# A transformer block on one core: another order of the opening, low parts moved to GpSimd, low rows placed in pieces, one scaling moved to VectorE

### What does this kernel compute?

```python
mod = (silu(c) @ wmod).reshape(1, 6, 1, -1)      # sa, ca, ga, sb, cb, gb; |ga|, |gb| >= 0.25
h = layernorm(x) * (1 + ca) + sa
q, k, v = split(einsum('bsd,dhf->bshf', h, w_qkv) + b_qkv)
q, k = rope(q), rope(k)
scores = q @ k / sqrt(192) + alibi               # causal
x = x + ga * (softmax(scores) @ v @ w_out + b_out)
h = layernorm(x) * (1 + cb) + sb
w = sigmoid(h @ Wg + bg); w = w * (w > 0.5)
x = x + gb * sum_e w[e] * (relu(h @ W1[e] + b1[e]) @ W2[e] + b2[e])
```

### What does the change do?

In the opening only query and key block 0 of the first head is projected ahead of the value tiles; blocks 1 to 3 come at steps 0 to 2. Low parts of input blocks 1 to 3, and the low parts of the first head's queries and keys, are made by GpSimd, no longer by VectorE. The high rows are placed from step 4 on (before: 3), and the low rows in four pieces at steps 8 to 11 (before: all at step 8). In the second norm the last block is scaled by VectorE, right behind its reciprocal.

```diff
-FIRST_PROJ_AT = {(0, 2): 0, (0, 3): 1, (1, 0): 3, (1, 1): 5, (1, 2): 7, ...
+FIRST_PROJ_AT = {(0, 1): 0, (0, 2): 1, (0, 3): 2, (1, 0): 5, (1, 1): 6, (1, 2): 7, ...
-FIRST_ROPE_AT = {(0, 2): -1, (0, 3): 0}
-FIRST_LOW_AT = {(0, 0): 0, (0, 1): 1, (0, 2): 2, (0, 3): 3}
-PLACE_HIGH_AT, PLACE_LOW_AT = 3, 8
+FIRST_ROPE_AT = {(0, 1): 0, (0, 2): 1, (0, 3): 2}
+PLACE_HIGH_AT, PLACE_LOW_AT = 4, (8, 9, 10, 11)
 # VectorE
             first = Head(0, 0)
-            first_low(0)
+            dve.wait_ge(s_mod, 2)
+            link(dve.tensor_tensor(hTl[:, 0:TB], qk[:, 0:TB], hTh[:, 0:TB], ALU.subtract), "hTl")
...
             rope(first, 0, psB[:, 2, :])
-            first_low(1)
-            rope(first, 1, psB[:, 3, :])
-            first_low(2)
-            first_low(3)
...
-                    rope(first, b, psB[:, b - 2, :])
-                for g, b in at_step(FIRST_LOW_AT, step):
-                    low_block(first.plus(g), b)
+                    rope(first, b, psB[:, (b + 2) % NB, :])
 # VectorE, scale_block(b), behind the reciprocal
+                if b == NB - 1:
+                    dve.wait_ge(s_x2, X0 + XS * NB)
+                    dve.wait_ge(s_xT, b - 1)
+                    for t in range(TPB):
+                        k = TPB * b + t
+                        dve.tensor_scalar(xn2[b % 2][:, t * P:(t + 1) * P], xt[:, k, :], mv[:, k, 0:1],
+                                          rstd[:, k:k + 1], ALU.subtract, ALU.mult).then_inc(s_xv, 1)
 # GpSimd
+            for b in range(1, NB):
+                c = slice(b * TB, (b + 1) * TB)
+                pool.wait_ge(s_mod, 2 * (b + 1))
+                pool.tensor_tensor(hTl[:, c], qk[:, c], hTh[:, c], ALU.subtract).then_inc(s_xl, 1)
             for b in range(NB):
                 sum_block(first, b)
-            projection_weights_low(first.plus(1))
+                if b:
+                    parts_low(0, b - 1)
+                else:
+                    projection_weights_low(first.plus(1))
+            parts_low(0, NB - 1)
...
-            scale(3)
             split_block(3)
 # TensorE
-            for b in range(2):
-                pe.wait_ge(s_v0, mark["hTl", b])
-                project(first, b, psB[:, 2 + b, :])
+            pe.wait_ge(s_v0, mark["hTl"])
+            project(first, 0, psB[:, 2, :])
...
-                    pe.wait_ge(s_v0, mark["hTl", step // TPB])
+                    wait(pe, s_xl, step // TPB)
 # SyncE
-                if t == PLACE_LOW_AT:
-                    place_low(first, 0)
-                    place_low(first, 1)
+                if t in PLACE_LOW_AT:
+                    k = PLACE_LOW_AT.index(t)
+                    place_low(first, k // 2, (k % 2,))
```

More of the change, by code:

```diff
@@ L126 @@
 MAX_FROM, MAX_PER = 7, 3
-FIRST_PROJ_AT = {(0, 2): 0, (0, 3): 1, (1, 0): 3, (1, 1): 5, (1, 2): 7, (1, 3): 9, (2, 0): 11, (2, 1): 13, (2, 2): 15, (2, 3): 16}
+FIRST_PROJ_AT = {(0, 1): 0, (0, 2): 1, (0, 3): 2, (1, 0): 5, (1, 1): 6, (1, 2): 7, (1, 3): 9, (2, 0): 11, (2, 1): 13, (2, 2): 15, (2, 3): 16}
 FIRST_HIGH_AT = {(0, 0): 0, (0, 1): 1, (0, 2): 2, (0, 3): 3, (1, 0): 7, (1, 1): 9, (1, 2): 11, (1, 3): 13}
-FIRST_ROPE_AT = {(0, 2): -1, (0, 3): 0}
-FIRST_LOW_AT = {(0, 0): 0, (0, 1): 1, (0, 2): 2, (0, 3): 3}
-PLACE_HIGH_AT, PLACE_LOW_AT = 3, 8
+FIRST_ROPE_AT = {(0, 1): 0, (0, 2): 1, (0, 3): 2}
+PLACE_HIGH_AT, PLACE_LOW_AT = 4, (8, 9, 10, 11)
 PLACE_SECOND_AT = 14
@@ L366, in build @@
         s_xn = sem("normalised_input_turned")
+        s_xl = sem("input_block_low_by_gpsimd")
         s_mod = sem("input_block_modulated")
@@ L424, in build @@
         s_sq = sem("block_deviation")
-        s_xs = sem("block_scaled")
+        s_xs = sem("block_scaled_by_gpsimd")
+        s_xv = sem("last_block_scaled_by_vector")
         s_xT = sem("normalised_block_turned")
@@ L545, in first_scale @@
                 mark["xn", b] = n[0]
[L547 to L552, removed]
             first_stats(0)
@@ L719, in _ @@
             rope(first, 0, psB[:, 2, :])
-            first_low(1)
-            rope(first, 1, psB[:, 3, :])
-            first_low(2)
-            first_low(3)
             dve.wait_ge(s_set, POOL_MAXIMA)
-            for step in range(-1, STEPS):
+            for step in range(STEPS):
                 k = step % VR
-                if 0 <= step < NT:
+                if step < NT:
                     dve.wait_ge(s_vcopy_a, step + 1)
@@ L1037, in rotate, with parts_low @@
                 pool.tensor_tensor(qk[:, t], qk[:, t], rope_sin[:, b % 2, :], ALU.subtract).then_inc(s_qk, 1)
-            def second_low(b):
+            def parts_low(g, b):
                 t = slice(b * TB, (b + 1) * TB)
-                pool.wait_ge(s_hi, NB + b + 1)
-                pool.tensor_tensor(qk_parts[1][:, 1, t], qk[:, t], qk_parts[1][:, 0, t],
+                pool.wait_ge(s_hi, NB * g + b + 1)
+                pool.tensor_tensor(qk_parts[g][:, 1, t], qk[:, t], qk_parts[g][:, 0, t],
                                    ALU.subtract).then_inc(s_lo, 1)
@@ L1066, in _ @@
                 if b:
-                    second_low(b - 1)
-            second_low(NB - 1)
+                    parts_low(1, b - 1)
+            parts_low(1, NB - 1)
             for b in range(NB):
@@ L1304, in _ @@
                     if g == 0:
-                        pe.wait_ge(s_v0, mark["hTl", b])
-                        project(first, b, psB[:, b - 2, :])
+                        wait(pe, s_xl, b)
+                        project(first, b, psB[:, (b + 2) % NB, :])
                     else:
@@ L1378, in turn_norm @@
             def turn_norm(b):
-                pe.wait_ge(s_xs, TPB * (b + 1))
+                if b < NB - 1:
+                    pe.wait_ge(s_xs, TPB * (b + 1))
+                else:
+                    pe.wait_ge(s_xv, TPB)
                 if b:
@@ L1506, in place_high, with place_low @@
                         sp.dma_start(rows[quarter(i), k, c].bitcast(F32), hi[src, c].bitcast(F32)).then_inc(signal, 16)
-            def place_low(g, part):
+            def place_low(g, part, halves=(0, 1)):
                 k = g.par
@@ L1511, in place_low @@
                 (k0, k1), (q0, q1) = PARTS[part]
-                for i in range(2):
+                for i in halves:
                     first, second = quarter(i), quarter(2 + i)
```

### Where does the old version spend its time?

One profiled execution on the slowest core, in us unless ns is written; L12 is line 12 of the kernel. 1 busy time (PEld: TensorE's weight loads), 2 busy tenths in 40 slices (PEclk: granted clock), 3 DMA queues, 4 the chain that ended last, 5 costly groups with the idle time before them and its releaser, 6 DMA issues.

```text
span 1064.5 us, 26710 instructions
## 1 busy us (share of the span) xinstructions
PE 1007.2 (95%) x10372; PEld 793.5 (75%) x10372; DVE 915.8 (86%) x1547; ACT 791.6 (74%) x992; POOL 741.6 (70%) x620
## 2 busy tenths in 40 slices
PE   4688999999999999999999999999999988999997
PEld 2455777887778787777887778787887856878776
DVE  7877799999999999999999999997757667888887
ACT  4474877778787877877778787877788677888885
POOL 3366889989899998989989899997778682000000
PEclk9896999999999999999999999998999999999999
DMA  8387343716435362553715445362730554023100
GB/s 219 116 276 163 78 118 59 155 41 126 93 74 144 49 139 67 100 121 55 154 40 127 103 64 137 57 136 61 202 122 20 219 88 73 13 77 59 31 11 10
DMA packets 141072, 106.37 MB, mean 100 GB/s; under 512 B 112361, under 2 KB 116978, under 8 KB 140178
## 3 DMA queue, kind: packets, MB, share of 16 engines
q1 hardware_dynamic: 140946, 104.67, 42.5%
HBM read 36.28 MB, written 17.89 MB: 51 GB/s over the span
## 4 chain that ended last, share of the span: by engine, by line
PE 47%; POOL 27%; issue 15%; DVE 7%; ACT 2%; DMA 1%; POOLq 0%; SPq 0%; DVEq 0%; ACTq 0%
POOL prob_lo L480 22%; PE psB L1169 8%; PE psA L1193 5%; PE psA L1196 5%; POOL qk L1013 3%; PE psB L1223 3%; PE psB L1225 3%; PE psA L1403 3%; PE psB L1227 3%; PE psB L1419 3%; PE psB L1421 2%; PE psA L1405 2%; PE psA L1404 2%; PE psB L1420 2%; DVE mxp L613 2%
## 5 line engine op out<-in xcount | busy, mean ns | idle before, releaser
L480 POOL TENSOR_TENSOR prob_lo<-prob,prob_hi 128x512 f16<-128x512 f32 x468 | 552.5, 1205 | 67.4 <-ACT prob L878 63.6
L877 ACT ACTIVATE prob_hi<-psA 128x1024 f16<-128x1024 f32 (+1 forms) x288 | 281.9, 979 | 156.7 <-PE psA L1196 84.2
L613 DVE TENSOR_REDUCE mxp<-psB 128x1 f32<-128x512 f32 (+3 forms) x640 | 347.7, 600 | 22.6 <-PE psB L1174 11.2
L878 ACT ACTIVATE prob<-psA 128x1024 f32<-128x1024 f32 (+1 forms) x288 | 280.7, 975 | 0.0
L1193 PE MATMUL psA<-Qx,Kx 69*128 69x512 f32 (+3 forms) x640 | 241.6, 382 | 3.0 <-ACT prob L878 2.2
L1223 PEld LDWEIGHTS psB<-v,prob_hi 128*128 128x128 f16 x2176 | 201.1, 96 | 57.6 <-issue 27.5
L1223 PE MATMUL psB<-v,prob_hi 128*128 128x65 f16 x2176 | 235.9, 194 | 8.2 <-POOL prob_lo L480 6.5
L1225 PE MATMUL psB<-v,prob_hi 128*128 128x64 f16 x2176 | 234.8, 196 | 0.0
L1227 PE MATMUL psB<-v,prob_lo 128*128 128x65 f16 x2176 | 233.1, 192 | 0.0
L1196 PE MATMUL psA<-Ql,Kl 128*128 128x512 f32 (+3 forms) x640 | 230.6, 371 | 0.0
L1169 PE MATMUL psB<-Kx,Qx 68*128 68x512 f32 (+3 forms) x640 | 207.5, 414 | 4.9 <-DVE mxp L613 3.4
(11 more groups left out here) (186 smaller groups left out, 1440.8 us busy)
## 6 DMA issues: line engine op xcount, KB each, us to landing
Kl<-qk_parts SPq DMA_DIRECT2D x128, 128.0 KB, 3.0
Ql<-qk_parts SPq DMA_DIRECT2D x64, 192.0 KB, 3.3
Kx<-qk_parts SPq DMA_DIRECT2D x64, 128.0 KB
v<-v_scratch SPq DMA_DIRECT2D x32, 256.0 KB, 5.6
att_scratch<-att SPq DMA_DIRECT2D x14, 512.0 KB, 4.1
Qx<-qk_parts SPq DMA_DIRECT2D x32, 192.0 KB
v_scratch<-prob_hi SPq DMA_DIRECT2D x16, 256.0 KB, 2.5
v_scratch<-prob_lo SPq DMA_DIRECT2D x16, 256.0 KB, 2.7
```

The lines of the kernel that those rows point to most:

```text
L480: engine.tensor_tensor(strip(prob_lo, h, j), prob[:, j % (2 * NP), c0:c1], strip(prob_hi, h, j), ALU.subtract).then_inc(s_pl[low_by(h, j)], 1)
L613: red = dve.tensor_reduce(mxp[:, qt, k0 // TB:k0 // TB + 1], ring(k)[:, col:col + w], AX.X, ALU.max)
L877: act.activation(prob_hi[:, 2 * n:2 * n + 2, :].rearrange("p a b -> p (a b)")[:, c0:c1], scores, ACT.Exp)
L878: act.activation(prob[:, 2 * (p % NP):2 * (p % NP) + 2, :].rearrange("p a b -> p (a b)")[:, c0:c1], scores, ACT.Exp).then_inc(s_exp, 1)
```

### How fast was the old version?

| | before |
|---|---|
| time, median of 3 | 1067.06 us (1066.41 to 1067.65) |
| profiled execution | 1066.27 us, span 1064.5 us |
| PE, matmul | 1007.2 us, 95% of the span |
| VectorE (DVE) | 915.8 us, 86% |
| ScalarE (ACT) | 791.6 us, 74% |
| GpSimd (POOL) | 741.6 us, 70% |
| mean granted TensorE clock | 0.982 |

### What did the forecast say?

The prediction took no engine as full in the opening, a chain across engines setting its end. Its terms, 3.5 + 2.8 + 2.0 = 8.3 us, gave 1058.8; less a little for overlap, 1059.5 us, range 1055 to 1064.

### Faster or slower?

The edit saved 1.2% of the run time.

The changed kernel takes 1054.70 us (median of four, 1052.14 to 1055.05) against 1067.06 us: ratio 0.9875, 95% interval 0.9847 to 0.9904, a gain of 12.4 us.

What follows compares the result with a forecast made beforehand.

Steps and rivals of the forecast that it cites:

- The rise in the opening: Opening: one projection ahead and low parts off VectorE let value tile 0 start some 4.5 us earlier; 3.5 us kept.
- The store held back by the run of transfers: First head: low-row transfers in pieces of four let value tile 8's store out between them, ending a copy's wait: 2.8 us.
- The scaling of the second norm: Second norm: VectorE does GpSimd's four scalings, turns start about 3 us earlier, TensorE then meets late hidden blocks: 2.0 us.
- I take off a little for overlap: Sum of the terms: overlap between the first two, opening and store, moves the forecast from 1058.8 to 1059.5 us.
- GpSimd as the new chain of the opening: Opening: GpSimd's added low parts bring the high rows 10 us later, first maxima wait, about 1069 us; chance of slower 0.05.

### Why was the prediction right in direction and too small?

The kernel became 12.4 us faster because three delays went, each of the same order, and none is the cause alone. Undone one at a time in the changed kernel, sixteen low-row transfers issued in one run cost 3.8 us (1058.48 against 1054.70 us), the second norm's last scaling put back on GpSimd 4.2 us (1058.85 us), and the low parts put back on VectorE 3.5 us (1058.18 us). Together that is 11.5 of the 12.4 us.

The prediction had named all three, at 2.8, 2.0 and 3.5 us. The step that failed is the price of the first two: it counted a wait by its idle time alone and put what follows the wait at nothing. Behind such waits TensorE came back at the lower of its two clock levels, and the two terms measured 3.8 and 4.2 us.

- **The rise in the opening, forecast 3.5 us: about right in size, wrong in its first reason.** The prediction said that value tile 0, the first step of the values, waits on TensorE behind the projection of block 1, which stands for a low part from VectorE; that it can start 4.5 us earlier; and that 3.5 us of this are left when the first head's row maxima begin. It did start 3.8 us earlier (32.35 to 28.53 us), and the first reduction of maxima came 4.9 us earlier (58.88 to 53.95 us). But the one hardly follows from the other. With the new order and the low parts back on VectorE, value tile 0 starts at 28.16 us and the first reduction comes at 57.72 us: 3.8 of the 4.9 us are the seven low parts in VectorE's queue. And with block 1 projected and rotated first again and the low parts left on GpSimd, the first reduction came at 53.36 us and the kernel took 1054.03 us: with the low parts on GpSimd, the place of the projection gains nothing. The prediction named this second reason too, but drew its size from the first. That the size came out near is luck.
- **The store held back by the run of transfers, forecast 2.8 us: mechanism right, term too small.** Two things were right: that the run delays the store of value tile 8, and that the copy of step 12 waits for that store although the trace of before named TensorE. With the run put back, the copy waited 3.30 us, and the trace named the store. What was missing is what follows the wait: TensorE paused (2.46 us before, 2.94 us with the run put back) and came back at the lower of its two clock levels, 1.2 instead of 2.4 GHz, with value matmuls 0.43 us apart instead of 0.23. With the low rows in pieces alone in the kernel before, VectorE was 2.8 us quicker from step 8 to step 12, as forecast, and another 1.3 us from step 12 to step 14, where the clock had stayed up. In all the term is 3.8 us undone in the changed kernel, and 3.2 us (2.2 to 4.6) made alone in the kernel before.
- **The scaling of the second norm, forecast 2.0 us: right at full clock, too small at the lower one.** At full clock the traces give 2.1 to 2.4 us. Made alone in the kernel before it was worth 4.2 us (1062.17 against 1066.41 us, interval 2.9 to 5.3), and undone in the changed kernel 4.2 us. Behind a wait of 3.4 us the last block's four transposes took 0.66 us in one execution and 1.12 us in two others. From the third block's transposes to the last store it was 191.5 us in the one and 193.6 and 194.1 us in the two, against 189.2 to 189.7 us in five kernels without the wait. The prediction read one trace, in which the clock had stayed up. That the lower clock is the usual case in the executions that left no trace is argued from the 4.2 us, not shown.
- **"I take off a little for overlap".** The prediction took 0.7 us off its sum. The three terms lie in series, and the leads add up along the trace (4.9 us at the first reduction, 7.9 at step 12, 9.1 at step 14); 0.7 us of the 9.1 are lost again by the end of the first head's maxima, where VectorE waits 0.60 us for TensorE. What had to be put on the sum, and outweighs this, was the clock behind two of the waits.
- **GpSimd as the new chain of the opening did not happen.** The prediction's way to the other side was that GpSimd's added low parts delay the high rows by 10 us. Its low parts of the input were done by 29.1 us (three in 3.74 us from 25.32), SyncE began to place the high rows at 44.76 us instead of 48.07, and the first maxima came earlier, not later.

The Trainium skill, page "Perfetto Trace Analysis", section "Optimizing Scalar/DVE Operations", says that moving work between VectorE and GpSimd might not help because they share a port. Here it helped, by 3.5 us: what counted was VectorE's queue, and GpSimd had been busy for only 7.0 of the 25.6 us from 25.4 to 51.0. The sharing can be seen all the same: in the kernel before, a rotation's subtraction on GpSimd took 1.26 us once and 1.76 to 1.79 us three times, each of the three beside a low part on VectorE.

The Trainium skill, page "GPSIMD Engine Reference", section "Engine selection", puts two-input elementwise work at about twice VectorE's time on GpSimd and one-input work near line rate. The first agrees: an input low part takes 1.28 us there and 0.69 us on VectorE (median of four). The second, read as near VectorE's time, does not hold for this scaling: four pieces of 128x128 with two per-partition scalars took 4.06 us on GpSimd and 1.11 us on VectorE.

What stays open: 0.9 us of the 12.4 is in none of the three parts, less than the executions of one kernel differ. The clock also falls where no edit acts: the last head's stretch took 43.2 us in the changed kernel's trace (granted clock 1.00), 44.7 us in four of the other traces and 46.1 to 46.2 us in three (0.72 between 740 and 750 us in the kernel before). Variants of both kernels are in each of these two groups, so every measured difference carries some of this.

### What carries over to other kernels?

Price a wait of TensorE by what follows it as well: here stalls of 2.5 to 3.4 us were in most traces followed by a stretch at the lower clock that cost another 1.3 to 2.5 us, so removing them gained more than their idle time. When several engines feed a pipeline, move work off the queue that has no gaps, even to an engine that takes twice as long for it, and don't take the first visible wait on another engine for the limit. Small stores that free a ring of buffers should not stand behind a long run of transfers in the same issue order; here eleven microseconds of issuing in one go cost a copy 3.3 us, four pieces cost nothing that can be seen.

### What did the runs show of the hardware that had not been expected?

The same wait of 3.4 us on TensorE, at the same place of the program (ahead of the last block's four transposes in the second norm), was followed by the full clock in one execution (transposes in 0.66 us, granted clock 1.00 over the ten microseconds around it) and by the lower clock in two others (1.12 us, granted clock 0.67 and 0.83). One trace therefore doesn't tell whether a wait will cost the clock. Nor does the spread of the executions by itself: the kernel with that wait put back ran from 1054.90 to 1062.30 us, but its longest execution owes 3.0 us to the last head's stretch and 2.4 us to another wait, for weights that landed late, and the kernel with the low parts back on VectorE, which has no such wait there, ran from 1055.37 to 1059.87 us. What told was a stretch that holds the wait and what follows it, compared over all traces: 191.5 us at the full clock, 193.6 and 194.1 us at the lower one, 189.2 to 189.7 us without the wait.
